# Gate logits of a mixture-of-experts block as nine further columns of two existing products

## The chip, the cores and the metric

One core of one Trainium2 chip. The metric is device time in microseconds of one execution of the whole program, inputs and weights in HBM, outputs back to HBM. Everything is float32 apart from two small bf16 one-hot products.

## The reference, cut to what matters

Sixteen images (36 patch tokens each) and sixteen texts (128 tokens each) are embedded into h of width 192, go through one linear-attention block with 12 heads, and then through a mixture of 8 experts:

```
h  = [image patches embedded ; text embedded]            # (16, 164, 192)
a  = causal linear attention over layernorm(h)           # elu+1 features, gate 1 + sigmoid(...)
h2 = h + norm_per_head(a) @ Wproj + bproj
x2 = (h2 - mean(h2)) / sqrt(var(h2) + 1e-5)
logits = x2 @ gate_w + gate_b ;  v = clip(x2 @ v_w + v_b, -3, 3)
top 2 of 8 logits -> softmax weights -> experts gelu(x2 @ w1 + b1) @ w2 + b2
out = h2 + weighted experts + features of a tridiagonal solve driven by v
```

The nine values per token (8 logits and v) are linear in x2, and x2 is a shifted and scaled h2.

## The kernel before, in words

The tokens lie in 24 tiles of 128 rows, three for each pair of batch entries: two text tiles and one with both images' rows. There are eight pairs. The program is written out by hand, one instruction stream for each engine, and semaphores order them; every engine and DMA queue works in order.

- *Head.* SyncE's queue loads patch weights and image windows (L313 to L317), ScalarE's queue the constants and the small tables (L439 to L448, with `small_in` counting them). VectorE builds the effective patch weights (L1171), folds squares of the windows (L1192) which ScalarE makes (L458), and makes statistics. TensorE does text rows (L768), patch products (L796), square sums (L792), thin bias sums (L804), weight products (L808 to L815), a filler `keep_clock` (L818; each call is one 384-column product of two records) and the value bias (L821). GpSimd clears row buffers (L388), after waiting for the folded squares, the square sums and the text. Here gates and normalization of the patches follow (L1202 to L1242).
- *Token stage.* For each tile normalized rows are transposed (L837), multiplied by `wtok` (L848: 192 value columns and 128 hidden gate columns) and by `wqk` (L858). VectorE takes values and gated hidden columns out of PSUM (`take_values`: L1297, L1300), TensorE transposes the latter (L866) and multiplies (L871).
- *Core.* 32 steps (two for each batch entry): score products (L926, L929), VectorE's mask (L1342), ScalarE's copy (L598), output products (L948, L953), head sums (L964), deviations (L616), reciprocal (L1369), spread (L975), normed outputs (L1380), output projection (`project_text` L986, `project_images` L993), residual (L1388, L1392), statistics (L1396, L1398), scales (`token_scales` L1404, L1406), normalized rows x2 (`token_norm` L634). From step 12 on the logits join: `token_transposes` (L1011) turn x2 into bank 6, ScalarE's `token_copy` (L642) takes it, `logits` (L1023, L1024) multiply by the gate weights into bank 7, and VectorE's `take_logits` (L1411) takes the result. There are 16 such groups, alternately of two text tiles and one image tile; ten lie in the core, six behind it, with fillers between them.
- *Choice.* `best` (L1417 and L1420) finds the two best of eight in 18 and then 6 tiles; gaps (L1482), one-hots (L1486, L1490), ranks (L1069, L1071), positions (L1502 to L1533). VectorE then waits for all stores of x2 (L1536) and builds pick matrices in four quarters (L1541 to L1546), which TensorE multiplies (L1080) after a filler of 14 calls (L1075). The lists start GpSimd's gathers (L418).
- *Order on SyncE's queue:* stores of six pairs (L328), w2 (L333, after all scores), b2 (L336), w1 (L339, after the last projections), stores of the last two pairs, later the solve and the output.
- *Experts.* 48 tiles of 128 tokens, L1104 to L1141 on TensorE, with ScalarE, VectorE and GpSimd beside it, then the planes are added to h (L1753) and written.

## Time and profile before

| | |
|---|---|
| median of three runs | 579.03 us (577.67 to 579.08) |
| the profiled execution | 579.36 us, its span 577.3 us |
| TensorE busy | 510.8 us (88%) |
| VectorE busy | 353.8 us (61%) |
| ScalarE busy | 300.6 us (52%) |
| GpSimd busy | 154.2 us (27%) |
| granted TensorE clock, mean | 0.974 |
| w2 load | 4608.0 KB, 15.0 us from issue to landing |
| w1 load | 4632.0 KB, 22.4 us from issue to landing |

The span goes from the first to the last instruction of the profiled execution. Busy times are shares of that span, not of the path; PE is TensorE (PEld its weight loads), DVE VectorE, ACT ScalarE, POOL GpSimd, SP SyncE, and a q behind one of these is its sequencer.
### The profile page before, as it was taken

What the parts mean: (1) busy time and instruction counts of PE and PEld (TensorE: products, weight loads), DVE (VectorE), ACT (ScalarE), POOL (GpSimd) and SP (SyncE); (2) the same over time, 40 slices, a digit from 0 to 9 for tenths busy, and PEclk for the clock granted to TensorE, in tenths of its full rate; (3) what the DMA queues carried; (4) which work ended last, traced back from release to release, by engine and by line L of the source; (5) the groups of instructions that cost most, each with busy time, mean ns of one, the idle gap of its engine ahead of it and who ended that gap; (6) DMA issues with size and microseconds to landing.
All of it is one profiled execution on the core that took longest, in us unless ns stands there. A gap on an engine that the chain in (4) does not pass through costs nothing.

```text
span 577.3 us, 12279 instructions
## 1 busy us (share of the span) xinstructions
PE 510.8 (88%) x4030; PEld 422.8 (73%) x4031; DVE 353.8 (61%) x1118; ACT 300.6 (52%) x737; POOL 154.2 (27%) x125
## 2 busy tenths in 40 slices
PE   3999888888888899999988889999999999999930
PEld 3999744445456677777655789999999999999930
DVE  2988846666467777777569845545672555445513
ACT  0063245667664566555330256767767766666610
POOL 0031111212010000000000135555555555656430
PEclk9999979999999999999999999999999999999985
DMA  8982000000000000000791013322224322223229
GB/s 301 379 300 90 1 1 0 1 1 2 0 1 3 2 22 23 23 23 22 291 428 55 8 28 47 49 43 41 41 44 47 48 44 41 41 41 48 36 23 301
DMA packets 30490, 42.38 MB, mean 73 GB/s; under 512 B 6054, under 2 KB 25804, under 8 KB 29996
## 3 DMA queue, kind: packets, MB, share of 16 engines
q1 hardware_dynamic: 17736, 27.98, 13.6%
q0 software_dynamic: 9216, 9.44, 11.4%
q10 hardware_dynamic: 3498, 4.46, 2.3%
q8 instruction: 21, 0.34, 0.3%
q14 instruction: 19, 0.16, 0.1%
HBM read 29.99 MB, written 11.87 MB: 72 GB/s over the span
## 4 chain that ended last, share of the span: by engine, by line
PE 64%; DVE 19%; DMA 6%; issue 5%; ACT 4%; SPq 0%; ACTq 0%; DVEq 0%; POOLq 0%
PE bank L1138 16%; PE bank L1112 5%; PE scores_ps L1112 5%; PE bank L1116 3%; PE scores_ps L1116 3%; PE bank L848 3%; PE scores_ps L796 3%; PE scores_ps L926 3%; DMA planes<-place_a,place_c 3%; DVE arena L1342 2%; DVE arena L1171 2%; DMA arena<-in_wpatch_dram 2%; PE bank L753 2%; PE bank L986 2%; DMA arena<-planes 1%
## 5 line engine op out<-in xcount | busy, mean ns | idle before, releaser
L1138 PE MATMUL bank<-arena,vx 128*128 x576 | 106.2, 334 | 0.0
L433 POOL DMA_INDIRECT planes<-place_a,place_c x48 | 77.9, 1623 | 89.9 <-ACT place_a L732 70.2
L1138 PEld LDWEIGHTS bank<-arena,vx 128*128 128x128 f32 x576 | 92.3, 190 | 5.7
L702 ACT ACTIVATE arena<-arena 128x1158 f32 x48 | 56.0, 1169 | 61.6 <-ACT vx L714 35.2
L418 POOL DMA_INDIRECT rows<-x_rows,place_c x48 | 47.9, 997 | 94.8 <-DVE place_c L1568 80.4
L1746 DVE TENSOR_TENSOR place_a<-bank,place_a 128x192 f32<-128x192 f32 x48 | 17.2, 358 | 79.2 <-PE bank L1138 64.9
L714 ACT ACTIVATE vx<-scores_ps,arena 128x128 f32<-128x128 f32 x144 | 39.8, 376 | 17.0 <-PE scores_ps L1116 16.9
L714 ACT ACTIVATE vx<-bank,arena 128x128 f32<-128x128 f32 x144 | 39.8, 375 | 15.4 <-PE bank L1116 14.5
L1342 DVE TENSOR_TENSOR arena<-scores_ps,cst 128x876 f32<-128x876 f32 x32 | 34.1, 1067 | 6.8 <-PE scores_ps L929 6.3
L1112 PE MATMUL scores_ps<-vx,arena 128*128 128x128 f32 x288 | 36.1, 275 | 0.0
L1112 PE MATMUL bank<-vx,arena 128*128 128x128 f32 x288 | 36.1, 275 | 0.0
L848 PE MATMUL bank<-place_c,arena 128*128 128x320 f32 (+1 forms) x96 | 32.6, 502 | 3.2 <-DVE arena L1300 3.2
L753 PE MATMUL bank<-cst,ones 128*128 128x384 f32 x94 | 34.3, 497 | 0.0
L1112 PEld LDWEIGHTS bank<-vx,arena 128*128 128x128 f32 x288 | 34.1, 192 | 0.0
L1112 PEld LDWEIGHTS scores_ps<-vx,arena 128*128 128x128 f32 x288 | 34.0, 192 | 0.0
L1369 DVE RECIPROCAL arena<-arena 64x164 f32<-64x164 f32 x16 | 18.7, 1170 | 24.9 <-ACT arena L616 24.9
L407 POOL TENSOR_TENSOR rows<-vx,place_a 128x360 f32<-128x360 f32 x8 | 6.4, 802 | 100.7 <-PE bank L953 82.0
L400 POOL TENSOR_TENSOR h<-h,attn_bias 128x576 f32<-128x576 f32 x8 | 12.4, 1553 | 69.5 <-DVE arena L1265 69.5
L926 PE MATMUL scores_ps<-rows,arena 32*128 32x256 f32 x192 | 22.6, 423 | 8.5 <-ACT arena L598 6.3
L1711 DVE COPY vx<-scores_ps 64x128 f32<-64x128 f32 x96 | 28.2, 294 | 1.4
L598 ACT ACTIVATE arena<-scores_ps 128x384 f32<-128x384 f32 x32 | 15.7, 490 | 23.4 <-DVE arena L1342 23.4
L1709 DVE COPY vx<-scores_ps 128x128 f32<-128x128 f32 x48 | 14.0, 292 | 22.6 <-issue 17.4
(301 smaller groups left out, 1079.3 us busy)
## 6 DMA issues: line engine op xcount, KB each, us to landing
arena<-in_w_dram SPq DMA_DIRECT2D x1, 4632.0 KB, 22.4
arena<-in_xwin_dram SPq DMA_DIRECT2D x2, 2304.0 KB, 29.6
arena<-in_w_dram SPq DMA_DIRECT2D x1, 4608.0 KB, 15.0
arena<-in_wpatch_dram SPq DMA_DIRECT2D x5, 864.0 KB, 13.6
planes<-zero SPq DMA_DIRECT2D x1, 2688.0 KB, 9.0
x_rows<-rows SPq DMA_DIRECT2D x8, 288.0 KB, 2.5
arena<-planes SPq DMA_DIRECT2D x4, 576.0 KB, 6.4
cst<-in_consts_dram ACTq DMA_DIRECT2D x1, 1050.0 KB, 10.5
```

What stands on the lines that cost most here:

```text
L418: pool.indirect_dma_start(out=xg[:, t % AHEAD, :], out_offset=None, in_=x2_rows, in_offset=bass.IndirectOffsetOnAxis(ap=from_row[:, t:t + ...
L433: pool.indirect_dma_start(out=planes, out_offset=bass.IndirectOffsetOnAxis(ap=to_row[:, t:t + 1].bitcast(U32), axis=0), in_=y2[:, t % 4, : ...
L702: A.activation(w1s[:, w, :], w1[:, ds(e * W1C, W1C)], ACT.Copy).then_inc(s["w1_copied"], 1)
L714: ins = A.activation(hT[:, w, 128 * c:128 * (c + 1)], bank[1 + 2 * w + c % 2][:, 128 * (c // 2):128 * (c // 2 + 1)], ACT.Gelu_apprx_tanh, ...
L753: nc.tensor.matmul(at[:, 0:384], ones[:, :], cst[:, 0:384], start=True, stop=True)
L848: ins = nc.tensor.matmul(bank[4 + n % 2][:, 0:TW], lhsT, wtok[at, f, :], start=late is None, stop=late is not None)
L926: nc.tensor.matmul(bank[r][:, 0:2 * NT], qk[at, 2 + c, q * L + NI:(q + 1) * L], qm[at, w, c, b].rearrange("p k n -> p (k n)"), start=True, ...
L1112: nc.tensor.matmul(bank[1 + 2 * w + c % 2][:, 128 * (c // 2):128 * (c // 2 + 1)], w1s[:, w, 128 * c:128 * (c + 1)], xgT[:, w, 0:128], star ...
L1116: last = nc.tensor.matmul(bank[1 + 2 * w + c % 2][:, 128 * (c // 2):128 * (c // 2 + 1)], w1s[lo:lo + 64, w, col:col + 128], xgT[lo:lo + 64 ...
L1138: last = nc.tensor.matmul(bank[5 + w][:, 0:D], hT[:, w, 128 * c:128 * (c + 1)], w2[:, c, ds(e0 * D, D)], start=c == 0, stop=c == FC - 1)
L1342: V.tensor_tensor(S[:, n % 2, :, 0:wide], scores_ps[:, :].rearrange("p (r n) -> p r n", r=STRIPS)[:, :, 0:wide], C("mask").unsqueeze(1).to ...
L1711: last = V.tensor_copy(xgT[lo:lo + 64, j % 2, 128:256], bank[0][64:128, 128:256])
```

## The change

`h` becomes `hx` with 201 columns a row. The head makes the gate weights less their column mean (the mean of h2 drops out), puts them as 9 columns behind `wtok`, and their product with Wproj and bproj as 9 columns behind `wp` and `bproj`. The token product gives h's share of the nine values (a small VectorE operation in `take_values` scales it back by the new `ln[:, 6]`), the output projection adds the attention's share through the residual, and three small VectorE operations in `token_scales` scale the sum and add the gate bias. Transposes, `token_copy`, `logits` and `take_logits` go. The best-of-eight search is one stretch of 21 tiles behind the last residual and one of 3. GpSimd's clearing no longer waits for the square sums.

```diff
+DX = D + NE + 1
+TX = TW + NE + 1
...
-        h = sb("h", [128, SLOTS, D])
+        hx = sb("hx", [128, SLOTS, DX])
+        h = hx[:, :, 0:D]
...
-        SMALL = 12
+        SMALL = 14
...
             pool.wait_ge(s["squares_folded"], 2 * (NK - 1))
-            pool.wait_ge(s["square_sums"], 1)
             pool.wait_ge(s["text_psum"], PAIRS)
             P.memset(p0[:, 0:zeroed], 0.0).then_inc(s["rows_cleared"], 1)
...
             for dst, src in ((table, "table"), (tb, "tok_b")):
                 act.dma_start(dst, a[src]).then_inc(s["table_in"], 16)
+            act.dma_start(gw[:, :, :], a["gate_w"]).then_inc(s["gate_in"], 16)
             for dst, src in ((wraw[:, :, :], "wattn"),
                              (lnwb[:, :], "lnwb"), (bqk0[:, :], "bqk"), (bvc0[:, :], "bv"), (wvT, "wv_t"), (wb2[:, :], "wb2"),
-                             (wp[:, :, :], "wproj"), (mnwb[:, :], "mnwb"), (bproj[:, :], "bproj"),
-                             (temp[:, 0:1], "temp"), (gw[:, :, :], "gate_w"),
+                             (wp[:, :, 0:D], "wproj"), (mnwb[:, :], "mnwb"), (bproj[:, 0:D], "bproj"),
+                             (wproj_t, "wproj_t"), (bproj_t[:, :], "bproj_t"), (temp[:, 0:1], "temp"), (gate_b[:, :], "gate_b"),
                              (spec[:, :, :], "spec")):
                 act.dma_start(dst, a[src]).then_inc(s["small_in"], 16)
...
             act.wait_ge(s["filled"], 1)
+            act.wait_ge(s["gate_products"], 1)
+            nc.scalar.activation(wp[:, :, D:DX], bank[7][:, 416:416 + GRP * (NE + 1)].rearrange("p (g n) -> p g n", g=GRP), ACT.Copy)
+            nc.scalar.activation(bproj[:, D:DX], bank[7][:, 440:440 + NE + 1], ACT.Copy).then_inc(s["gate_columns_ready"], 1)
...
-            nc.scalar.activation(wp[:, :, :].rearrange("p g n -> p (g n)"), bank[7][:, 0:GRP * D], ACT.Copy)
+            nc.scalar.activation(wp[:, :, :].rearrange("p g n -> p (g n)"), bank[7][:, 0:GRP * DX], ACT.Copy)
...
-                    act.wait_ge(s["x2T_psum"], 2 * i - 2)
                 A.activation(x2[:, i % 2, k], h[:, n, :], ACT.Identity, scale=ln[:, 1, n:n + 1], bias=ln[:, 2, n:n + 1]).then_inc(s["x2_ready"], 1)
-
-            def token_copy(g):
...
-                A.activation(x2T[0:DH, :, :].rearrange("p u n -> p (u n)")[:, 0:wide], src[0:DH, 0:wide], ACT.Copy).then_inc(s["x2T_taken"], 1)
...
-                    if step >= 12:
-                        token_copy(m - 6)
...
-            token_copy(LATE)
...
-            token_copy(LATE + 1)
-            token_copy(LATE + 2)
...
-            for g in range(LATE + 3, 2 * PAIRS):
-                token_copy(g)
...
+            pe.wait_ge(s["gate_in"], 16)
+            for f, rows_ in enumerate((128, 64)):
+                last = nc.tensor.matmul(bank[6][:, 400:400 + NE + 1], ones[0:rows_, :], gw[0:rows_, f, :], start=f == 0, stop=f == 1)
+            last.then_inc(s["gate_sums"], 1)
...
                     last.then_inc(s["square_sums"], 1)
+                    pe.wait_ge(s["small_in"], 16 * SMALL)
+                    pe.wait_ge(s["gate_weights_ready"], 1)
+                    for c in range(GRP + 1):
+                        for f, rows_ in enumerate((128, 64)):
+                            lhsT = (wproj_t[0:rows_, f, 128 * c:128 * (c + 1)] if c < GRP
+                                    else bproj_t[0:rows_, f:f + 1].to_broadcast([rows_, 128]))
+                            at = 416 + (NE + 1) * c if c < GRP else 440
+                            last = nc.tensor.matmul(bank[7][:, at:at + NE + 1], lhsT, wtok[0:rows_, f, TW:TX],
+                                                    start=f == 0, stop=f == 1)
+                    last.then_inc(s["gate_products"], 1)
...
+            pe.wait_ge(s["gate_columns_ready"], 1)
             for g in range(GRP):
-                last = nc.tensor.matmul(bank[6][:, 0:D], mnwb[:, 1:2].to_broadcast([128, 128]), wp[:, g, :],
+                last = nc.tensor.matmul(bank[6][:, 0:DX], mnwb[:, 1:2].to_broadcast([128, 128]), wp[:, g, :],
                                         start=g == 0, stop=g == GRP - 1)
             pe.wait_ge(s["turn_ready"], 1)
             for g in range(GRP):
-                last = nc.tensor.matmul(bank[7][:, D * g:D * (g + 1)], turn_w, wp[:, g, :], start=True, stop=True)
+                last = nc.tensor.matmul(bank[7][:, DX * g:DX * (g + 1)], turn_w, wp[:, g, :], start=True, stop=True)
             last.then_inc(s["attn_bias_sums"], 1)
...
-                ins = nc.tensor.matmul(bank[4 + n % 2][:, 0:TW], lhsT, wtok[at, f, :], start=late is None, stop=late is not None)
+                ins = nc.tensor.matmul(bank[4 + n % 2][:, 0:TX], lhsT, wtok[at, f, :], start=late is None, stop=late is not None)
...
-                if q >= 5:
-                    pe.wait_ge(s["x2T_taken"], min(q - 4, LATE))
...
-                if q >= 5:
-                    pe.wait_ge(s["logit_taken"], min(q - 4, LATE))
                 for g in range(GRP):
-                    last = nc.tensor.matmul(bank[7][:, 0:D], oT[:, g, :], wp[:, g, :], start=g == 0, stop=g == GRP - 1)
+                    last = nc.tensor.matmul(bank[7][:, 0:DX], oT[:, g, :], wp[:, g, :], start=g == 0, stop=g == GRP - 1)
                 last.then_inc(s["text_proj"], 1)
 
             def project_images(i):
                 pe.wait_ge(s["o_normed"], 2 * i + 2)
                 pe.wait_ge(s["scale_copied"], 2 * i + 2)
                 for g in range(GRP):
-                    last = nc.tensor.matmul(bank[5][:, 0:D], oTimg[:, i % 2, g, :], wp[:, g, :], start=g == 0, stop=g == GRP - 1)
+                    last = nc.tensor.matmul(bank[5][:, 0:DX], oTimg[:, i % 2, g, :], wp[:, g, :], start=g == 0, stop=g == GRP - 1)
                 last.then_inc(s["img_proj"], 1)
-
-            def token_transposes(g):
...
-                last.then_inc(s["x2T_psum"], 1)
-
-            def logits(g):
-                pe.wait_ge(s["x2T_taken"], g + 1)
-                if g < LATE:
-                    pe.wait_ge(s["text_res"], g + 4)
-                if g >= 1:
-                    pe.wait_ge(s["logit_taken"], g)
-                for j in range(2 - g % 2):
-                    at = (bank[7] if g < LATE else bank[2])[:, D + (NE + 1) * j:D + (NE + 1) * (j + 1)]
-                    nc.tensor.matmul(at, x2T[0:DH, j, 0:128], gw[0:DH, 0, :], start=True, stop=False)
-                    last = nc.tensor.matmul(at, x2T[0:DH + 1, j, 128:256], gw[0:DH + 1, 1, :], start=False, stop=True)
-                last.then_inc(s["logit_psum"], 1)
...
-                    if step >= 12:
-                        token_transposes(m - 6)
...
-                    if step >= 13:
-                        logits(m - 6)
...
             keep_clock(bank[1], 1)
             head_sums(B - 1)
             project_text(B - 2)
-            token_transposes(LATE)
-            keep_clock(bank[1], 3)
+            keep_clock(bank[1], 4)
             spread(B - 1)
-            logits(LATE)
+            keep_clock(bank[1], 1)
             project_text(B - 1)
             project_images(PAIRS - 1)
-            for g in range(LATE + 1, 2 * PAIRS):
-                token_transposes(g)
-                keep_clock(bank[3], 1)
-                logits(g)
-                keep_clock(bank[3], 2)
+            keep_clock(bank[3], 7)
...
+            dve.wait_ge(s["gate_in"], 16)
+            dve.wait_ge(s["gate_sums"], 1)
+            V.scalar_tensor_tensor(wtok[:, :, TW:TX], bank[6][:, 400:400 + NE + 1].unsqueeze(1).to_broadcast([128, 2, NE + 1]),
+                                   -1.0 / D, gw[:, :, :], ALU.mult, ALU.add).then_inc(s["gate_weights_ready"], 1)
...
+            V.tensor_tensor(ln[:, 6, :], ln[:, 3, :], ln[:, 0, :], ALU.mult)
...
+                V.scalar_tensor_tensor(hx[:, n, D:DX], bank[4 + n % 2][:, TW:TX], ln[:, 6, n:n + 1], attn_bias[:, D:DX], ALU.mult, ALU.add)
...
-                V.tensor_tensor(h[:, n, :], h[:, n, :], bank[7][:, 0:D], ALU.add).then_inc(s["text_res"], 1)
+                V.tensor_tensor(hx[:, n, :], hx[:, n, :], bank[7][:, 0:DX], ALU.add).then_inc(s["text_res"], 1)
...
-                V.tensor_tensor(h[:, 3 * i + 2, :], h[:, 3 * i + 2, :], bank[5][:, 0:D], ALU.add).then_inc(s["img_res"], 1)
+                V.tensor_tensor(hx[:, 3 * i + 2, :], hx[:, 3 * i + 2, :], bank[5][:, 0:DX], ALU.add).then_inc(s["img_res"], 1)
...
                 V.scalar_tensor_tensor(ln[:, 2, at], mv[:, at, 0], -1.0, ln[:, 1, at], ALU.mult, ALU.mult).then_inc(s["scale2_ready"], 1)
-
-            def take_logits(g):
-                n, count = 3 * (g // 2) + 2 * (g % 2), 2 - g % 2
-                dve.wait_ge(s["logit_psum"], g + 1)
-                V.tensor_copy(lg[:, n:n + count, :].rearrange("p s e -> p (s e)"),
-                              (bank[7] if g < LATE else bank[2])[:, D:D + (NE + 1) * count]).then_inc(s["logit_taken"], 1)
+                for n in range(3 * i, 3 * i + 3):
+                    ch.done(V.scalar_tensor_tensor(lg[:, n, :], hx[:, n, D:DX], ln[:, 1, n:n + 1], gate_b[:, :], ALU.mult, ALU.add))
+                ch.sync()
...
-                    if step >= 14:
-                        take_logits(m - 7)
...
             normed_outputs(B - 2)
             text_rows(B - 3)
-            take_logits(LATE - 1)
             head_scales(B - 1)
             text_rows(B - 2)
             token_scales(PAIRS - 2)
             normed_outputs(B - 1)
-            take_logits(LATE)
-            text_rows(B - 1)
-            image_rows(PAIRS - 1)
-            take_logits(LATE + 1)
-            token_scales(PAIRS - 1)
             ch.done(V.memset(vsel[:, :, :], 0.0))
             ch.done(V.tensor_copy(beforeb[:, :], C("before")))
             ch.done(V.memset(onesb[:, :], 1.0))
-            ch.sync()
-            take_logits(LATE + 2)
-            dve.wait_ge(s["logit_taken"], LATE + 2)
-            best(0, 3 * (PAIRS - 2))
-            for g in range(LATE + 3, 2 * PAIRS):
-                take_logits(g)
-            dve.wait_ge(s["logit_taken"], 2 * PAIRS)
-            best(3 * (PAIRS - 2), SLOTS)
+            text_rows(B - 1)
+            image_rows(PAIRS - 1)
+            best(0, 3 * (PAIRS - 1))
+            token_scales(PAIRS - 1)
+            best(3 * (PAIRS - 1), SLOTS)
...
+    arr["wproj_t"] = fold(np.pad(f["L0_attn_Wproj"].T, ((0, 0), (0, GRP * 128 - D))))
+    arr["bproj_t"] = fold(f["L0_attn_bproj"])
+    arr["gate_w"] = fold(np.concatenate([f["L0_ffn_gate_w"], f["L0_ffn_v_w"][:, None]], 1))
+    arr["gate_b"] = rep(np.concatenate([f["L0_ffn_gate_b"], f["L0_ffn_v_b"].reshape(1)]))
```

## Rows read from the trace of the kernel before

**Rows 1.** The page's chain that ended last, by engine
```profile
PE 64%; DVE 19%; DMA 6%; issue 5%; ACT 4%; SPq 0%; ACTq 0%; DVEq 0%; POOLq 0%
```

**Rows 2.** Timeline of the head (start us, us, engine, line, operation, [idle before])
```profile
18.42 9.90 ACTq L448 DMA_DIRECT2D spec<-in_spec_dram  x1
...
31.32 1.28 ACT L458 ACT_TABLE_LOAD   x1 [31.17 <-DMA arena<-in_xwin_dram]
...
36.80 12.44 DVE L1192 TENSOR_TENSOR rows<-rows 128x512 f32<-128x512 f32 x16
...
55.36 3.94 POOL L388 MEMSET rows<- 128x4608 f32 x1 [20.04 <-PE bank L792]
...
56.19 3.14 DVE L1213 TENSOR_SCALAR arena<-arena 128x6 f32<-128x6 f32 x1
...
66.41 0.17 DVE L1213 TENSOR_SCALAR arena<-arena 128x2 f32<-128x2 f32 x1
```

**Rows 3.** Timeline; window: busy PE, PEld, DVE, ACT, POOL; granted clock, DMA, GB/s
```profile
61.01 2.86 PE L804 MATMUL bank<-lnwb,place_b 128*128 128x1 f32 x20
...
66.09 3.39 PE L753 MATMUL bank<-cst,ones 128*128 128x384 f32 x10
...
71.51 0.68 PE L821 MATMUL bank<-cst,bvc 96*128 96x96 f32 x4 [2.03 <-DVE bvc L1246]
...
73.41:79.50 6.09, 5.90 (x15) 3.08 (x16) 1.01 (x5) 1.90 (x7) 1.40 (x1) 0.50 0.01 3
```

**Rows 4.** Chain in order of time (start us, us, what), token stage
```profile
119.47 0.26 DVE vx L1297
119.74 0.20 DVE arena L1300
```

**Rows 5.** Timeline of VectorE and the chain in order of time, core
```profile
180.87 1.07 DVE L1342 TENSOR_TENSOR arena<-scores_ps,cst 128x876 f32<-128x876 f32 x1
...
194.62 1.07 DVE L1342 TENSOR_TENSOR arena<-scores_ps,cst 128x876 f32<-128x876 f32 x1
...
209.04 1.07 DVE L1342 TENSOR_TENSOR arena<-scores_ps,cst 128x876 f32<-128x876 f32 x1
...
223.91 1.07 DVE L1342 TENSOR_TENSOR arena<-scores_ps,cst 128x876 f32<-128x876 f32 x1
...
248.94 0.32 PE bank L1023 x2
...
249.71 0.22 PE bank L1024 x2
```

**Rows 6.** Timeline of VectorE behind the core
```profile
286.00 0.18 DVE L1398 BATCH_NORM_AGGREGATE mv<-st 128x2 f32<-128x6 f32 x1
...
290.05 1.31 DVE L1417 MAX8 arena<-arena 128x8 f32<-128x8 f32 x18
...
293.98 0.17 DVE L1411 COPY arena<-scores_ps 128x9 f32<-128x9 f32 x1
...
300.54 0.20 DVE L1482 TENSOR_TENSOR wk<-arena 128x24 f32<-128x24 f32 x1
```

**Rows 7.** Timeline of SyncE's queue; the last store by tile; timeline of VectorE
```profile
278.21 0.49 SPq L333 DMA_DIRECT2D arena<-in_w_dram  x1
...
L328 SPq DMA_DIRECT2D x_rows<-rows x1: 377/377/377, 290.9 to 290.9; - x1
...
DMA to landing us min/median/max: 18.2/18.2/18.2
...
309.66 0.21 DVE L1533 CAST place_b<-place_b 128x96 f32<-128x96 int32 x1
309.90 0.76 DVE L1541 TENSOR_TENSOR rows<-place_b,cst 128x576 f32<-128x576 f32 x1
```

**Rows 8.** Timeline of TensorE, fillers and picks
```profile
302.57 9.19 PE L753 MATMUL bank<-cst,ones 128*128 128x384 f32 x28
...
325.25 2.92 PE L1080 MATMUL bank<-vx,rows 128*128 128x96 f32 x24 [0.88 <-DVE rows L1546]
```

57 lines of the change are left out of this document (15 added, 42 removed).

## The prediction

> **What bounds the kernel now.** I read the page's chain first. The chain that ended last is 64% TensorE, but that is mostly the expert loop behind 330 us, which the change leaves alone [rows 1]. So I took the stages that it touches, one by one, from the chain in order of time and from the timelines of the engines.
>
> The head (0 to 73 us) ends on a VectorE chain: a [128 x 6] subtraction-and-clamp took 3.14 us there, where the same line took 0.17 us later, because GpSimd was clearing 4608 columns (55.36 to 59.30) and both end together [rows 2]. TensorE has its filler of ten records from 66.09 to 69.48, then waits, and multiplies the value bias at 71.51. After that wait its granted clock is 0.50 (1.2 GHz) from 73.41 to 79.50 [rows 3].
>
> The token stage (74 to 156 us) is a loop in which each tile's two PSUM reads on VectorE lie on the chain [rows 4].
>
> The core (159 to 277 us): four mask steps (VectorE L1342 x4) take 13.75 us before the gate work joins (180.87 to 194.62) and 14.87 us with it (209.04 to 223.91) [rows 5].
>
> Behind the core the chain goes through the last five logit groups. VectorE is done with the last row's statistics at 286.18, but starts on the gap of the two best only at 300.54 [rows 6]. The reader should then look at what stands behind that: the line at 309.90 needs all normalized rows stored, and the last store was issued at 290.9 and landed 18.2 us later, at 309.1, because it queues behind two expert weight loads of 4.6 MB each (the table of the profile has them). The load of w2 was issued at 278.21, right behind the store of six pairs. VectorE came at 309.87, only 0.8 us after the landing [rows 7]. **This 0.8 us decides the forecast.**
>
> **The change, part by part.**
>
> *Head.* Removed: GpSimd's wait for the image square sums (L386). Its clearing of 3.94 us then starts when the squares are folded (36.80 + 12.44 = 49.24) and is over by 53.2, before the clamp. VectorE's chain is shorter by 3.1 - 0.17, say 3.0 us. Beside the clearing now lie 16 statistics of one input. No row has these two side by side; if they were blocked it would cost 3.9 us of which 3.0 was already paid, if not, 0. I take 0. The Trainium skill (SBUF — State Buffer, "Summary: rules for kernel authors") says that only a vector instruction in a two-port mode, or one with two SBUF inputs against a GpSimd read, is held by GpSimd, so a clearing costs the statistics nothing; by it the figure is 0 too, and no row here shows it.
>
> Added on TensorE: one sum of the gate weights and three gate products, 8 matmuls = 16 records, all thin. The thin ones of L804 took 2.86 us for 20 [rows 3], so 0.143 x 16 = 2.3 us, all on its in-order queue ahead of the filler. The filler (3.39 us, unchanged) ends at 71.8 instead of 69.48, and the value bias goes out at 71.8 instead of 71.51: VectorE, at 68.5 to 70, is no longer the one that is late. The stall on VectorE is thus worth nothing by itself, and the head is 0.3 us later. But TensorE no longer idles for 2.0 us, only for about 1.2 us before the first transposes. I take it that the clock stays at 2.4 GHz. The stretch at 0.50 held 5.90 us of matmuls, so at most 2.95 us come back; a part waits for ScalarE, I take 2.0. Head: -1.7 (bounds +0.3 and -2.7).
>
> Added on ScalarE's DMA queue: three loads and one brought forward (gate weights, transposed projection, its bias, gate bias), and two existing ones that now land in strided rows. The issue of the last load took 9.90 us and ended at 28.32, and the queue next waited for the image windows until 31.17 [rows 2]. Some 500 more row pieces of queue come to 2 to 4 us; the squares may start about 3 us later before VectorE's folding at 36.80 starves. Priced at 0, 1 us and a lost clock as the other end. The two thin ScalarE copies and VectorE's two small operations (0.1 to 0.2 us each) are covered, since TensorE is late.
>
> *Token stage.* 24 more VectorE operations, 9 columns from PSUM. In the chain 192 columns cost 0.26 us and 128 columns 0.20 us, that is 0.94 ns a column [rows 4]; 9 columns: 0.20 - 119 x 0.00094 = 0.09 us, and all three of a group are ahead of the `sg` product that TensorE transposes: 24 x 0.09 = 2.1 us. Products 329 wide instead of 320: 8 ns a record, about four on the chain in each of eight rounds, 0.25. Stage: +2.35 (bounds: 1.2 if half of them fall into waits, 3.8 at 0.15 each).
>
> *Core.* Out: 10 transposition groups, 10 logit groups, their 10 ScalarE copies and 10 VectorE copies, and the waits of head sums and text projections on them. One two-tile logit group is 0.99 us on the chain [rows 5]. From step 13 to 28 the odd-to-even steps shrink back to the earlier pattern: four periods of 14.87 become 13.75, 4.4 us. Step 29 loses a 0.99 us group, and step 31 has the text projection 0.4 us sooner. Against this, 14 text and 7 image projections of 201 columns, 0.03 us each (0.6), and three more 9-column operations in each of `token_scales`: 0.35 us in an even-to-odd step, where VectorE is just in time, but TensorE has over 1 us to spare behind it; 0.2 in all. Core: -5.0 (bounds -4.0 and -5.8).
>
> *Behind the core.* The last projections end as before (the filler of 4 is 0.2 us longer than transposes and 3). Statistics 286.4; the best of 21 tiles at 3.93 / 18 = 0.218 us each, 4.6 us; scales and three logit rows 0.9; three more tiles 0.7: the gap starts at 292.6 instead of 300.54, **7.9 us earlier** [rows 6]. Yet VectorE now stands before the store wait. w2 still goes out right behind the store of pair six, and from there to the last landing are 309.1 - 278.2 = 30.9 us of queue that the change does not touch (the second-last and last row groups are late or early behind w1 alike). So of the 7.9 us only the 0.8 counts, plus what head, stage and core move the issue of w2.
>
> *TensorE before the picks.* Its filler of 14 (9.19 us) now ends some 6 us before the first picks, and it has sat idle 4 us before the ranks. After 3.9 us that held only 0.7 of matmuls the clock was at 0.50, and it came back after 6.1 us of work [rows 3]. The last quarter of the picks took 2.92 us, after 0.88 of waiting for VectorE [rows 8]; at half clock the first takes 5.8, and the next three give back 0.88 each: +0.4.
>
> **Sum:** -1.7 + 2.35 - 5.0 - 0.8 + 0.4 = -4.8 us (rounded). Against the profiled execution (579.36 us, span 577.3) 574.6; it lies 0.33 us above the median of the runs, 579.03, from which I get **574.2 us**.
>
> **Rivals.**
> - *The clock falls at 72 us all the same* (idle of 1.2 us and a sparse start). For: it fell there before. Against: the long idle is filled. +2.0: 576.2. With the ScalarE queue late by a second such blocked issue, +1 more: 577.2.
> - *The core doesn't get shorter*: another wait takes the place of the logit groups (VectorE with its longer `token_scales`). For: masks follow without idle time there. Against: 13.75 us was reached with all but three small operations of it. Then head and stage leave +0.65, less 0.8, plus 0.4: 579.3, no change.
> - *The stores don't decide* (the queue gets through sooner): VectorE goes on at 309.87 - 7.9 - 4.35 = 297.6 instead of 304.7, 7.1 us more, and the 0.4 isn't lost: 566.7. Against: the queue is full from 278 to 309 us.
> - *Slower: TensorE stays at 1.2 GHz through the picks.* In the idle time that the store wait makes, the clock falls; if it isn't back within the first quarter, the 96 records need 4 x 5.84 = 23.4 us beginning at 308.7, to 332.1, where they would end at 323.7: +8.4, 582.6. It decides once the slow state lasts longer than some 10 us; rows 3 show 6.1, with TensorE nearly always busy as it would be here. The Trainium skill (TensorE: Matmul & The Clock Gate, "HAM oscillation — how this bites in real kernels") has the rule against this change, that each idle gap sets the engine back to half its clock; by it alone the first quarter is slow and the cost is the 0.4 above.
>
> **How the numbers follow.** Forecast 0.52; clock falls at 72 us 0.20, with the late queue 0.05; stores don't decide 0.05; core not shorter 0.10; picks slow 0.08. A measurement of this kernel can tell about 0.3% (1.7 us) from no change. Faster by more: 0.52 + 0.20 + 0.05 + 0.05 = 0.82; within: 0.10; slower: 0.08. Low end: forecast with the cheap ends of stage and core, 574.2 - 1.2 - 0.8 - 1.0 (clock) = 571.2. High end: the dear stage on top of the lost clock, 577.7, drawn out to 578.6 to take in part of the third case.
>
> **What would show it.** Right: an idle time of about 7 us on VectorE ahead of L1541's line, ended by the store; w2 issued near 273.8; clamp 0.17 us; clock 1.00 from 73 to 80 us; four core steps in about 13.9 us. Wrong: no such idle time (then nearer 567), four steps still at 14.9, a clock of 0.50 near 75 us or through all picks, or a token stage longer by over 4 us.

## The result, and the profile after

The kernel after takes **581.27 us** (median; 579.76 to 582.53), the kernel before 578.74 in the same comparison: ratio **1.0039, 95% interval 1.0022 to 1.0057**. It is slower by 0.4%, where 574.2 us was forecast and slower had a chance of 0.08. The profiled execution of after is 581.5 us with a span of 579.5, 2.2 more than before's.

The span by stages. Each border is the start of one line of VectorE that both kernels have; "forecast" are the terms of the prediction's sum.

| stage | before us | after us | change | forecast |
|---|---|---|---|---|
| start to values of the first tiles | 79.47 | 82.74 | +3.27 | -1.7 |
| to the first mask of the core | 79.79 | 81.16 | +1.37 | +2.35 |
| core, first to last mask | 111.42 | 107.24 | -4.18 | -5.0 |
| last mask to the descriptors (L1541, now L1493) | 39.22 | 37.80 | -1.42 | -0.8 |
| picks, to the first expert's copy | 23.00 | 23.01 | 0 | +0.4 |
| to the first expert's product | 8.61 | 10.19 | +1.58 | 0 |
| 48 expert tiles | 212.08 | 212.46 | +0.38 | 0 |
| to the first final addition, and to the end | 23.71 | 24.90 | +1.19 | 0 |

Head, timeline of TensorE in after (columns as in [rows 3]):
```profile
53.89 1.84 PE L787 MATMUL bank<-ones,rows 128*128 128x1 f32 x16
55.59 1.32 PE L797 MATMUL bank<-place_c,place_a 128*128 128x9 f32 x8
56.84 0.91 PE L797 MATMUL bank<-place_c,bproj_t 128*128 128x9 f32 x4
57.69 7.55 PE L801 MATMUL bank<-arena 128*128 128x193 f32 x36
65.08 3.16 PE L809 MATMUL bank<-lnwb,place_b 128*128 128x1 f32 x20
...
72.72 4.13 PE L744 MATMUL bank<-cst,ones 128*128 128x384 f32 x10
76.69 0.58 PE L827 MATMUL bank<-cst,bvc 96*128 96x96 f32 x4
```
The same 36 patch records took 6.15 us in before, here 7.55; the filler starts at 72.72, not 66.09, and only behind it the value bias goes out, at 76.69 (before 71.51, [rows 3]). The windows of this stretch say why (busy PE, PEld, DVE, ACT, POOL; granted clock, DMA share, GB/s):
```profile
53.00:57.00 4.00, 4.00 (x33) 3.92 (x31) 2.80 (x29) 0.00 (x0) 0.84 (x4) 1.00 0.00 0
57.00:61.00 4.00, 4.00 (x16) 3.95 (x17) 3.25 (x12) 1.84 (x4) 0.00 (x0) 0.57 0.00 0
61.00:67.00 6.00, 6.00 (x40) 5.91 (x39) 4.81 (x25) 0.29 (x1) 0.00 (x0) 1.00 0.00 0
67.00:74.00 7.00, 7.00 (x26) 6.33 (x26) 3.52 (x18) 1.66 (x5) 0.00 (x0) 0.53 0.01 2
74.00:83.00 9.00, 7.19 (x30) 4.26 (x29) 2.25 (x8) 3.60 (x10) 1.34 (x1) 0.99 0.01 2
```
TensorE's clock falls twice to 1.2 GHz while the profile has the engine busy for all of 53 to 74 us. From 74 on it is at 2.4 GHz, as forecast; the fall only came earlier. VectorE, whose clamp (the 128x6 subtraction, now L1179) takes 0.17 us, stands idle for the value bias (timeline of VectorE):
```profile
73.04 0.14 DVE L1213 TENSOR_TENSOR bvc<-bank,bvc 96x2 f32<-96x2 f32 x1
...
77.37 0.36 DVE L1218 COPY bv<-bank 128x192 f32<-128x192 f32 x1 [3.85 <-PE bank L827]
78.17 0.34 DVE L1231 TENSOR_SCALAR arena<-hx,mv,ln 128x128 f32<-128x128 f32 x1 [0.43 <-DVE bv L1218]
```
The core is the regular pattern that was forecast: masks of the same kind 13.8 us apart to the end (timeline of VectorE, answering to [rows 5]):
```profile
199.34 1.07 DVE L1310 TENSOR_TENSOR arena<-scores_ps,cst 128x876 f32<-128x876 f32 x1
...
213.17 1.07 DVE L1310 TENSOR_TENSOR arena<-scores_ps,cst 128x876 f32<-128x876 f32 x1
...
227.00 1.07 DVE L1310 TENSOR_TENSOR arena<-scores_ps,cst 128x876 f32<-128x876 f32 x1
```
Behind it, the choice is done 8.9 us sooner (291.64 against 300.54, [rows 6]), and the store wait takes it back (timeline of VectorE, then SyncE's queue, then the chain in order of time):
```profile
291.64 0.20 DVE L1434 TENSOR_TENSOR wk<-arena 128x24 f32<-128x24 f32 x1
...
301.08 0.21 DVE L1485 CAST place_b<-place_b 128x96 f32<-128x96 int32 x1
308.94 0.76 DVE L1493 TENSOR_TENSOR rows<-place_b,cst 128x576 f32<-128x576 f32 x1 [7.65 <-DMA x_rows<-rows]
```
```profile
277.77 0.49 SPq L337 DMA_DIRECT2D arena<-in_w_dram  x1
```
```profile
291.79 17.03 DMA x_rows<-rows
```
The load of w2 goes out at 277.77 and the last store lands at 308.82: 31.05 us, in before 30.9 [rows 7]. Of VectorE's lead of 8.9 us, 7.65 us have become idle time.

### The profile page after: what moved, and what is told of

Same layout as the page of the kernel before. It is cut to its first block, busy times and chain, and to the rows that moved or that the text cites. A ratio compares the mean times of both kernels' runs of the same rounds, so it can differ in the third digit from the quotient of the medians.

```text
span 579.5 us, 11967 instructions
## 1 busy us (share of the span) xinstructions
PE 498.8 (86%) x3890; PEld 413.0 (71%) x3891; DVE 355.9 (61%) x1151; ACT 294.1 (51%) x723; POOL 152.8 (26%) x125
## 4 chain that ended last, share of the span: by engine, by line
PE 60%; DVE 20%; DMA 8%; issue 6%; ACT 4%; SPq 0%; DVEq 0%; POOLq 0%; ACTq 0%
PE bank L1100 18%; PE scores_ps L1074 6%; PE bank L1074 6%; DVE arena L1310 4%; PE scores_ps L1078 4%; PE bank L1078 4%; PE scores_ps L801 3%; PE bank L854 3%; DMA x_rows<-rows 3%; DVE arena L1133 2%; DMA arena<-in_wpatch_dram 2%; PE scores_ps L932 2%; DVE arena L1337 2%; DMA arena<-planes 1%; DVE rows L1328 1%
## 5 line engine op out<-in xcount | busy, mean ns | idle before, releaser
L854 PE MATMUL bank<-place_c,arena 128*128 128x329 f32 (+1 forms) x96 | 31.4, 483 | 4.1 <-DVE arena L1268 4.1
L403 POOL TENSOR_TENSOR hx<-hx,attn_bias 128x576 f32<-128x576 f32 x8 | 11.9, 1484 | 80.0 <-DVE arena L1232 80.0
L744 PE MATMUL bank<-cst,ones 128*128 128x384 f32 x78 | 29.0, 519 | 0.0
```

What stands on the lines that cost most here:

```text
L744: nc.tensor.matmul(at[:, 0:384], ones[:, :], cst[:, 0:384], start=True, stop=True)
L854: ins = nc.tensor.matmul(bank[4 + n % 2][:, 0:TX], lhsT, wtok[at, f, :], start=late is None, stop=late is not None)
```

## The experiments

All of them in one table: median, ratio to before with its interval, and from the one profiled execution of each the stretches before the first mask in which TensorE's granted clock was 0.50 (rounded out to whole us), the start of the first norms and of the first mask, and the time from the last mask to the descriptors.

| kernel | us | ratio | clock at 0.50 | norms | mask | to descriptors |
|---|---|---|---|---|---|---|
| before | 578.74 | 1 | 72-80 | 72.76 | 159.26 | 39.22 |
| before_again | 579.55 | one run | 63-71 | 73.72 | 158.03 | 39.22 |
| clear_early | 579.13 | 0.9976 (0.9957-0.9996) | 63-71 | 73.77 | 158.09 | 39.23 |
| before_w1_last | 578.79 | 0.9999 (0.9987-1.0012) | 64-69, 74-79 | 72.50 | 158.16 | 39.23 |
| thin_added2 | 584.46 | 1.0080 (1.0064-1.0097) | 56-64, 70-74, 80-84 | 77.77 | 163.37 | 39.21 |
| thin_again | 583.89 | 1.0074 (1.0053-1.0094) | 56-64, 70-74, 87-91 | 77.96 | 163.61 | 39.21 |
| wide_added | 586.29 | 1.0103 (1.0069-1.0137) | 57-65, 71-78 | 80.99 | 165.32 | 39.22 |
| thin_apart | 581.50 | 1.0038 (1.0024-1.0052) | 67-71 | 74.51 | 158.81 | 39.20 |
| after | 581.27 | 1.0039 (1.0022-1.0057) | 57-61, 67-75 | 78.17 | 163.90 | 37.80 |
| after_again | 580.02 | 1.0019 (1.0006-1.0033) | 65-73 | 76.44 | 162.18 | 37.68 |
| gate_split | 578.84 | 0.9999 (0.9982-1.0016) | 66-73 | 76.47 | 162.20 | 38.01 |
| bias_first | 579.49 | 1.0006 (0.9989-1.0023) | 65-76 | 73.41 | 162.43 | 37.97 |
| rows_out | 578.69 | 0.9992 (0.9971-1.0013) | 56-64, 70-74, 80-85 | 78.38 | 164.43 | 37.59 |
| stores_aside | 580.56 | 1.0022 (1.0010-1.0034) | 58-63, 69-73, 79-83 | 76.80 | 164.98 | 37.85 |
| w1_last | 572.45 | 0.9869 (0.9850-0.9887) | 56-64, 70-75, 80-85 | 78.40 | 166.74 | 30.18 |
| three_moves | 569.10 | 0.9824 (0.9804-0.9844) | 67-82 | 74.89 | 162.91 | 29.97 |
| three_moves_fill | 569.56 | 0.9835 (0.9818-0.9851) | 67-71 | 74.26 | 160.00 | 30.20 |

The two theories to begin with: the gain behind the core is swallowed by the store wait, and the head is longer because TensorE's queue and its clock got worse. A third question was the price of the 24 new operations in the token stage.

### The store wait

**stores_aside**: the last two stores of normalized rows on ScalarE's queue.
```diff
-            for i in range(PAIRS - 2, PAIRS):
-                store_rows(i)
...
+            for i in range(PAIRS - 2, PAIRS):
+                act.wait_ge(s["x2_ready"], 3 * (i + 1))
+                act.dma_start(x2d[:, 3 * i:3 * i + 3, :], x2[:, i % 2]).then_inc(s[f"x2_stored{i % 2}"], 16)
             act.wait_ge(s["gap_ready"], 1)
```

> Kernel after, but the last two stores of normalized rows go out on ScalarE's queue. Theory (the 7.9 us that the choice wins is swallowed by the store wait; in the profile of after VectorE waits 7.65 us there, until 308.94): the stores land within some 5 us of their issue near 291.5, VectorE starts on the descriptors near 301.3 to 302, and the time is 5.5 to 7.5 us below that of after: 574 to 576 us, ratio to before 0.992 to 0.996. Rival (the two loads of 4.6 MB hold the DMA engines themselves, so a store lands late on any queue): the wait stays over 5 us and the time stays within 1 us of after, 580.5 to 582.

My theory failed here. The stores, by tile, in stores_aside (count, first and last start, then landing):
```profile
L682 ACTq DMA_DIRECT2D x_rows<-rows x2: 383/389/395, 291.4 to 292.9; - x2
...
DMA to landing us min/median/max: 17.1/17.4/17.7
```
On a queue with nothing else in it a store issued at 291.4 still took 17 us, and VectorE waited 7.5 us. What makes the store late is not that it stands behind the load in one queue: a load under way delays it from another queue as well. The Trainium skill (Trainium Kernel Development and Optimization, "Key Constraints") says that the queues share the 16 DMA engines and that a second one only saves issue time; by that rule, the trace agrees. It adds that they interleave, and the trace agrees there too. DMA packets from 296 to 304 us in stores_aside, by queue (packets, MB, share of 16 engines; q1 is SyncE's, q10 ScalarE's):
```profile
q1 hardware_dynamic: 94, 3.48, 106.9%
q10 hardware_dynamic: 93, 0.07, 2.6%
```
The counts are those of one packet each in turn, but a packet of the load held 37 KB and one of the stores 0.75 KB. So only 93 of the stores' 800 packets passed in these 8 us. From 305 to 309.5 us, with the bulk of the load through, 698 followed.

**w1_last**: so the load of w1 must not be under way when the stores go out.
```diff
-            sp.dma_start(w1, a["w1"]).then_inc(s["w1_in"], 16)
             for i in range(PAIRS - 2, PAIRS):
                 store_rows(i)
+            sp.dma_start(w1, a["w1"]).then_inc(s["w1_in"], 16)
```

> Kernel after, but the load of w1 (4.6 MB) is issued behind the last two stores of normalized rows, not ahead of them. The run with the stores on ScalarE's queue still saw them land 17.4 us after issue, at the end of the weight load, and VectorE wait 7.5 us, so another queue was no way around. Theory (the load already under way keeps the DMA engines full, whatever queue a store is on; issued later it can't): the stores land by 297, behind w2 alone (issued 277.8, landed after 15), the wait before the descriptors is under 0.5 us, they start near 301.5, and w1 lands near 309, before anyone reads it. Time 5 to 7.5 us below after (574 to 576.5), or 4 if TensorE's picks become late or lose clock. Rival (something else, such as the read of w1 on ScalarE, is then late and eats it): VectorE's wait is gone, but the first expert's products start within 2 us of after.

The theory held, with two figures off. The timeline of VectorE in w1_last, and the last stores by tile:
```profile
303.90 0.21 DVE L1485 CAST place_b<-place_b 128x96 f32<-128x96 int32 x1
304.14 0.76 DVE L1493 TENSOR_TENSOR rows<-place_b,cst 128x576 f32<-128x576 f32 x1
```
```profile
L332 SPq DMA_DIRECT2D x_rows<-rows x2: 377/377/377, 287.2 to 294.6; - x2
...
DMA to landing us min/median/max: 6.3/9.6/12.9
```
There is no idle time before the descriptors any more. The stores landed at 300.1 and 300.9, not by 297: w2 went out at 280.59 here, and behind it stands b2's load of 768 KB, which landed at 299.3 and which I had left out. VectorE came at 304.1, so 3.2 us were to spare. From the last mask to them it is 30.18 us, 7.62 less than in after, in a profile whose masks come late for the reason of the next section. By the medians it is 8.8 us below after (581.27) and 7.6 below after_again, more than the 5 to 7.5 expected; 1.6 us of the difference to after's profile lie at the first expert, a draw of the clock (see after_again). w1 landed 17.6 us after its issue at 295.03, at 312.6; the first expert's copy came 23.01 us behind the descriptors, in the others after 23.00 to 23.16.

**before_w1_last**: the same move in before.

> Kernel before, with only the load of w1 moved behind the last two stores. Theory (the 6.9 us that w1_last gained over after is the work that the choice in one stretch had already saved, let through): here VectorE reaches the descriptors late anyway (0.8 us behind the store), so the move alone is worth 0 to 1 us: ratio 0.998 to 1.000, mask of the last step to descriptors 38.4 to 39.2 us (before 39.22, after 37.80, w1_last 30.18). Rival (the move is a gain of its own, for instance less DMA traffic beside the choice): 3 us or more below before.

Worth nothing (0.9999; 39.23 us from the last mask to the descriptors). The choice in one stretch saves 9.0 us up to the descriptors once the move lets it through (39.22 against 30.18). Alone, the first gives 1.4 us there and the move nothing.

### The head

**thin_added2**: before, with after's additions to TensorE's queue, which nothing reads, and VectorE's wait for the first of them (its line is not printed here).
```diff
+            for f, rows_ in enumerate((128, 64)):
+                last = nc.tensor.matmul(bank[6][:, 400:400 + NE + 1], ones[0:rows_, :], ones[0:rows_, 0:NE + 1], start=f == 0, stop=f == 1)
+            last.then_inc(s["gate_sums"], 1)
...
                     last.then_inc(s["square_sums"], 1)
+                    for c in range(GRP + 1):
+                        for f, rows_ in enumerate((128, 64)):
+                            at = 416 + (NE + 1) * c if c < GRP else 440
+                            nc.tensor.matmul(bank[7][:, at:at + NE + 1], ones[0:rows_, :], ones[0:rows_, 0:NE + 1], start=f == 0, stop=f == 1)
```

> Kernel before, with nothing added but 8 thin products (16 records) of 9 columns of ones at the places in TensorE's queue where after has its gate products, and VectorE's wait for the first of them; no one reads them. Theory (TensorE's queue and its clock made the head longer): the clock falls to 0.50 somewhere between 56 and 66 us and is low for 3 to 9 us before the value bias, which before had not; the first norms start 3 to 5.5 us later than 72.76; time 1.5 to 4.5 us above before, ratio 1.003 to 1.008. Rival (the head of after is late because of what the new products wait for, the loads or ScalarE's two copies): the first norms start at most 1 us later, and the time is within 1 us of before.

> The kernel thin_added2 once more, beside wide_added on the same chip. Theory: ratio 1.006 to 1.010 again; a fall of the clock between 56 and 67 and another by 74, first norms between 76.5 and 78.5. Rival (one execution's bad luck): norms below 75.5 and a ratio below 1.005.

Both held, the first at the upper end of its range: 1.0080 and 1.0074, that is 4.3 to 4.6 us for 16 records which I had priced at 2.3 us of queue and 0.3 us of time. In the profiles, thin_added2 is 5.5 us above before, 4.1 of it ahead of the first mask and 1.4 in the tail, of which the last section speaks. The profile of thin_added2 has 57 to 64 at low clock with TensorE busy throughout:
```profile
57.00:64.00 7.00, 7.00 (x26) 6.92 (x26) 6.92 (x15) 1.58 (x2) 3.35 (x4) 0.56 0.00 0
```

**wide_added**: the same, each record 192 columns wide.
```diff
-                            nc.tensor.matmul(bank[7][:, at:at + NE + 1], ones[0:rows_, :], ones[0:rows_, 0:NE + 1], start=f == 0, stop=f == 1)
+                            nc.tensor.matmul(bank[7][:, 256:448], ones[0:rows_, :], cst[0:rows_, 0:192], start=f == 0, stop=f == 1)
```

> As thin_added2 (kernel before with 16 records added to TensorE's queue in the head, read by no one), but each record 192 columns wide in place of 9. Theory (it is thin records, between which the engine is busy by the profile but does little, that make the clock fall): the 12 records take 1.8 to 2.1 us at full clock (18 of 193 columns took 3.2), no fall of the clock before 60, the 36 patch records take 6.15 us, the first norms start 2.3 to 3.5 us later than before (72.5 to 73.7), and the time is 2 to 3.5 us above before: ratio 1.003 to 1.006, below the 1.008 of the thin ones although there is more to multiply. Rival (any added work in this queue costs so much): the clock falls in the same place, norms at 77 or later, ratio 1.008 or more.

My theory of thin records fell: with wide ones the clock falls in the same place (57.4), and the kernel is no faster (1.0103; the intervals overlap). What was left of the theory is the place: with 12 more records right behind the 16 square sums the clock had fallen by 59 us in all executions but those of bias_first and after_again.

**thin_apart** and **gate_split** put the 12 records 18 patch records further on, in thin_added2 and in after:
```diff
+                if g == PAIRS - 1:
                     for c in range(GRP + 1):
```

> As thin_added2 (kernel before with 16 thin records added), but the 12 added ones stand between the last two patch products (18 records later), as in gate_split. wide_added has shown that the width of the added records does not matter: it was 586.3 us, with the fall at 57.7. Theory (what matters is that they stand right behind the 16 thin records of the square sums; in the three kernels that had 18 patch records between, the clock never fell before 65 us): no fall before 62, the two groups of 18 patch records take 3.2 us each, not 8.6 to 8.9 together, the first norms start at 75 to 76.5, not 77.8 to 78.0, and the ratio is 1.003 to 1.006, not 1.0074 to 1.008. Rival (place does not matter, gate_split was luck): a fall near 57 to 60, norms near 77.8, ratio 1.007 or more.

> Kernel after, but the three gate products (12 thin records) stand between the last two patch products, not right behind the 16 thin records of the text square sums. Theory (28 thin records in a row, 53.9 to 57.7, are what made the clock fall to 0.50 at 57.4): with the run broken in two by 18 wide records the first fall is gone, L801's last records take 6.15 us again, not 7.5, and the first norms start about 1.3 us earlier than 78.17; the second fall at 67.7 may stay. Time 0.5 to 1.5 us below after. Rival (the fall depends on how much thin work there is in all, not on its order): the clock falls at some other place by 60 us and the time is that of after within 0.5 us.

Timeline of TensorE in thin_apart:
```profile
53.77 1.84 PE L795 MATMUL bank<-ones,rows 128*128 128x1 f32 x16
55.47 3.20 PE L805 MATMUL bank<-arena 128*128 128x193 f32 x18
58.51 1.87 PE L802 MATMUL bank<-ones 128*128 128x9 f32 x12
60.31 3.22 PE L805 MATMUL bank<-arena 128*128 128x193 f32 x18
```
The theory held: both groups of patch records at full speed, the first mask at 158.81 in place of 163.4 to 163.6, and the cost halved, to 1.0038. (The norms were even earlier than I had given.) It is not only the profiled executions: the mean granted clock was 0.967 to 0.969 in all eight of thin_added2 and thin_again, and 0.969 to 0.974 in the ten of thin_apart. Over all runs, the clock had fallen by 59 us in 7 of 9 executions with the records right behind the square sums, in none of 4 with the 18 between, in none of 4 without added records. gate_split is 1.2 us below after_again, with intervals that overlap, and 2.4 below after: likely a gain, not shown by itself. That its fall at 66 remained was to be expected, since before_again has one at 63 as well. What about that place trips the clock stays open.

**clear_early**: before, without GpSimd's wait.
```diff
-            pool.wait_ge(s["square_sums"], 1)
```

> Kernel before, with nothing changed but that GpSimd no longer waits for the image square sums ahead of its clearing. Head, theory: the clearing lies beside statistics, the clamp takes 0.17 us instead of 3.14, the value bias goes out at 69.5 instead of 71.51 behind the unchanged filler, the first norms start 1.7 to 2.3 us earlier, and the clock no longer falls at 72.6; 1.5 to 3 us by the start of the core. Head, rival: the clock falls anyway and the gain by the first mask is under 1 us. Tail, theory (in after, GpSimd's third last scatter starts 2.6 us after the one before it has landed, with an instruction load on the DMA queue between; its program is one wait shorter, which moves the place where it loads): here too the step from the last expert product taken to the first final addition is 13.4 to 13.8 us, in before 12.34. Tail, rival (the rows 201 wide make it): 12.3. Time 0.5 us above to 2 us below before.

The clamp took 0.17 us, as in after, and VectorE was ready for the value bias at 68.9. It got the product at 73.32, since the clock fell at 63, so that the filler ended at 72.6. The first mask came at 158.09, in before_again at 158.03: the wait was worth nothing there. The runs as a whole were faster by 0.24% (0.04 to 0.43), which I can't place in the profile. It may come from executions in which the clock falls late, as in the first profile of before, where TensorE did wait for VectorE; that is not shown. For the tail the theory fell, see below.

**bias_first**: in after, the value bias ahead of the filler.
```diff
-            keep_clock(bank[3], 5)
             pe.wait_ge(s["value_bias"], 1)
             for k in range(2):
...
             last.then_inc(s["value_bias_turned"], 1)
+            keep_clock(bank[1], 5)
```

> Kernel after, but TensorE multiplies the value bias ahead of its ten filler records in the head, not behind them. Theory (the filler of 4.13 us, started at 72.72 in place of 66.09, has turned from cover into the last thing before the first norms at 78.17): the first norms start 3 to 3.8 us earlier, near 74.5 to 75.2, and the time is 2.5 to 3.8 us below after: 577.5 to 579 us. Rival (the filler is what brings the clock back; with the transposes among it TensorE is no sooner through the start of the token stage): the first norms are earlier, but the second group of tiles is less than 1 us earlier and the time is that of after within 1 us.

The time, 579.49, lies between the two; in mechanism the rival was nearer. The norms are 4.8 us earlier than in after (73.41), but TensorE then stood in its filler until 77.4 and began the transposes there, so that the values of the first tiles came 1.5 us sooner only. Even these 1.5 us are no gain of the order: bias_first had no fall at 57, and after_again, without one either, has its values at 81.01 and its first mask at 162.18, here 81.24 and 162.43. The filler had to become shorter as well (three_moves).

**after_again** and **before_again**: what varies between executions of one kernel?

> Kernel after once more, unchanged. Read for what varies between executions. Theory (the place where TensorE's clock falls is not set by the kernel's order alone: the same queue showed the fall at 57.0, 58.8 and 56.9 us in three kernels equal up to there): the time is 580 to 582.5 us again; core 107.2 us from first to last mask and 37.8 to 38.0 from there to the descriptors, both within 0.2; the first norms anywhere from 76.5 to 78.5; the fall at 333.8 and the late scatter in the tail each present or not. Rival (all is set by the kernel): norms at 78.17 and the first mask at 163.9 within 0.2.

> Kernel before once more, unchanged, for the same question. Theory: first norms at 72.5 to 74, with the fall of the clock somewhere between 62 and 80; core 111.42 within 0.1; last mask to descriptors 39.2 within 0.1. The tail (last expert product to first final addition) 12.3 or 13.3 to 13.8: if the longer one turns up here, it is not of the change. Rival: everything as in the first profile of before within 0.2.

The theory held, but for norms at 76.44 where I had given 76.5 at the least. Before's clock fell at 63, not at 72, in its second execution (windows of before_again, to compare with [rows 3]):
```profile
62.00:73.00 11.00, 11.00 (x44) 9.06 (x44) 8.59 (x42) 3.24 (x8) 0.00 (x0) 0.69 0.01 1
73.00:79.50 6.50, 5.01 (x23) 2.67 (x23) 3.23 (x13) 2.45 (x9) 1.40 (x1) 1.00 0.01 3
```
and after_again had no fall at 57. The core was 107.18 and 111.37 us, within 0.06 of the first profiles. The +1.58 us at the first expert's product is such a draw too: TensorE at 0.50 for some 3 us from 333, present in before_again, clear_early and thin_apart, absent in before, w1_last and stores_aside. It is not of the change.

### The 24 operations of the token stage

**rows_out**: after without them.
```diff
-                V.scalar_tensor_tensor(hx[:, n, D:DX], bank[4 + n % 2][:, TW:TX], ln[:, 6, n:n + 1], attn_bias[:, D:DX], ALU.mult, ALU.add)
...
+            V.memset(hx[:, :, D:DX], 0.0)
```

> Kernel after without the 24 operations of 9 columns in the token stage; the nine columns of every token row start at 0, so the token's own part of the gate logits is left out. Theory (each stands on the chain of its tile at 0.06 us net: the stage from the second group of tiles to the first mask is 1.37 us longer in after than in before): that stretch is 1.0 to 1.6 us shorter than the 81.16 us of after, and the time 0.5 to 1.7 us below after. Rival (the wider products, 329 columns in place of 320, make the stage longer): less than 0.5 us.

w1_last had the same clock pattern up to there (the table), so the two can be compared by stage: from the values of the first tiles to the first mask 82.42 us with the operations, 80.02 without, 2.40 us for 24, 0.10 each. Against thin_added2 (79.77, before's token stage with nearly the same falls) 0.25 us are left for the wider products. The expected 1.0 to 1.6 us below after's 81.16 came out as 1.14, but by luck: after's first round is a shorter one, for which see the next section. By the medians it is 1.3 to 2.6 us below after_again and after.

### All together

**three_moves**: after with w1 last, the value bias ahead of a filler of one call, and the gate products split off. **three_moves_fill**: four calls of filler more.
```diff
+            keep_clock(bank[3], 4)
             pe.wait_ge(s["value_bias"], 1)
...
-            keep_clock(bank[1], 5)
+            keep_clock(bank[1], 1)
```
(The first line is three_moves_fill alone, the last two stand against bias_first.)

> Kernel after with w1 behind the last stores, the value bias multiplied ahead of the filler and that filler cut from ten records to two, and the gate products between the last two patch products. Theory (the three costs are in different stages and add up; w1 -8.9 us by the medians, -6.9 by the profile; each of the other two -1.8 and -2.4 by the medians): first norms at 72 to 74.5 us, last mask to descriptors 30.2, time 566.5 to 570.5, ratio 0.979 to 0.985. Rival (the clock falls whatever the order, and without the filler it stays low in the first token rounds): the first norms are early but the first mask is no sooner than the 162.2 of gate_split; time 571 to 573, as w1_last.

> As three_moves, with eight filler records again in the 3.34 us in which TensorE waited for the value bias there (69.5 to 72.9). Theory (that idle time kept the clock at 0.50 from 67.9 to 81.7, so that the first token rounds ran at half speed): the clock is back at 1.00 by 76, the start of the second group of tiles comes 0.8 to 2 us sooner after the first norms (5.8 in place of 6.80), and the time is 0.5 to 1.5 us below three_moves: 567.5 to 568.7, ratio 0.980 to 0.982. Rival (the filler ends later than VectorE is ready, or the clock falls anyway): 569 to 570.5.

three_moves is the fastest median, 569.1 us, **1.8% below before** (1.6 to 2.0) and below both kernels. Its first mask came no sooner than in gate_split: with 3.34 us of idle time before the value bias the clock was low from 67 to 82, as the rival had it, and the time held all the same. It is 0.45% below w1_last, with intervals that don't overlap; which of the two head moves makes that isn't separated. With the filler back the low stretch is over at 71 and the first mask comes at 160.0, the earliest with the gate columns in it, but the median is not lower: the two intervals overlap. That profiled execution is the fastest of its four (567.34 against 569.40 to 569.75), so the 160.0 speaks for itself alone.

## Why the prediction was wrong

- **Head, -1.7 forecast, +3.3 measured: the step that failed.** It is the term "0.3 us later": 16 records at 0.143 us on TensorE's queue, hidden by the 2.0 us that it had to spare. In after the filler starts 6.63 us later (72.72, before 66.09). The records are 2.7 us of it, near their price. The other 3.9 us are old records that now ran at 1.2 GHz, 1.4 in the patch products and 2.6 from there to the filler, and no term of the sum was for that. The first norms start 5.41 us later. thin_added2 shows that it is the queue: the same records in before, read by no one, move the norms to 77.77 and cost 4.3 to 4.6 us; 18 records further on they cost half (thin_apart).
  The second term, 2.0 us back from a clock that stays up for the first tiles, came out in the pair of profiles (norms to values: 4.57 us, before 6.71; 5.41 less 2.14 is the stage's 3.27), but it rested on one draw. I took over one execution's fall of the clock, at 73.41 behind an idle time of 2.0 us, and explained it by that idle time. In the three other executions of before's TensorE queue (before_again, clear_early, before_w1_last) it fell at 63 to 65, without such an idle time; in two of them nothing was low at 73 that could be won back, in the third it fell once more at 75. The rival with the fall at 72 was priced by the same mistaken place.
  Right were the clamp of 0.17 us, worth nothing, and the clearing beside the statistics, at no cost (they took 4.24 us, in before 4.25 without it). The loads added to ScalarE's queue, priced at 0, moved VectorE's folding by 0.1 us (36.90, before 36.80).
- **Token stage, +2.35: right in its price; +1.37 measured.** An operation costs 0.10 us in place of 0.09, the width 0.25. From the third tile's values to the first mask after takes 74.99 us and before 72.59, +2.40 (rows_out 72.87). The first round is 1.03 us shorter (6.17 against 7.20), and that I had not foreseen. Timelines of GpSimd and VectorE in before, then of VectorE and GpSimd in after:
```profile
82.10 1.40 POOL L400 TENSOR_TENSOR h<-h,attn_bias 128x576 f32<-128x576 f32 x1 [6.14 <-DVE arena L1265]
82.42 1.45 DVE L1309 SCALAR_TENSOR_TENSOR arena<-arena 128x328 f32<-128x328 f32 x1 [0.39 <-ACT arena L536]
```
```profile
85.58 0.50 DVE L1277 SCALAR_TENSOR_TENSOR arena<-arena 128x328 f32<-128x328 f32 x1
85.64 1.64 POOL L403 TENSOR_TENSOR hx<-hx,attn_bias 128x576 f32<-128x576 f32 x1 [4.33 <-DVE arena L1232]
```
  VectorE's operation took 1.42 to 1.69 us in the eleven executions in which GpSimd's addition had started before it (all eight of before's token stage, and w1_last, stores_aside and rows_out), and 0.50 us in the six in which it started 0.01 to 0.06 us ahead. In these seventeen executions the gain goes with who comes first; no experiment sets the order by itself.
- **Core, -5.0: right in mechanism, 0.8 too much.** 13.83 us for four steps where about 13.9 was forecast, which is 4.2 us over the four periods. The last steps, which were to add 1.4 us against 0.8 of dearer operations, gave nothing net. The core is 4.1 to 4.2 us shorter whichever profiles of the two orders are paired.
- **Behind the core: right, and for the stated reason.** The choice is 8.9 us sooner (7.9 forecast), the store wait of 7.65 us eats it, and 31.05 us from the issue of w2 to the last landing are the 30.9 of before. Of the 1.42 us gained, 0.7 are the margin before the wait (0.8 forecast); 0.9 are that w2 goes out 6.63 us behind the last mask, in before 7.53, which I had not forecast. w2 went out at 277.77, not 273.8: the head came 5.0 us and the core 0.8 us above the forecast, the token stage 1.0 and this last term 0.9 below.
- **Picks, +0.4: nothing.** TensorE was at 0.50 from 306 to 316, yet the stage is 23.01 us long, before 23.00: before's first two quarters ran partly cold too. The rival of cold picks is out.
- **The start and the end of the experts, 0 forecast, +3.2 measured.** 1.6 us are the clock's fall at 333, a draw; 1.2 are the tail, for which see the last section.

The range was too narrow since no case in it let the head become longer by more than 1.3 us, although the change adds 16 records to the queue that ends it.

## What to carry to other kernels

Time won ahead of a wait is worth only what the wait lets through: look for what is late next, and move that in the same change (here a load of 4.6 MB issued before a store that someone waits for; 0.4% slower became 1.3% faster by one line). A second queue did not get the store past the load. One profile shows one draw of the clock; take a second of the same kernel before you put a gain on a stretch at low clock, and price added matrix records in a queue without slack by an experiment, not by their width. Where a filler stands before the last product of a stage, ask whether it still ends before its successor is ready.

## What the hardware did that I had not expected

- TensorE's clock fell while the engine was busy in all of 57 to 61 us (4.00 of 4.00 us) and with patch products of 193 columns in the queue. The Trainium skill (TensorE: Matmul & The Clock Gate, "HAM oscillation — how this bites in real kernels") tells of falls through idle gaps; here is one without any that the profile shows, and 192 columns in place of 9 did not prevent it.
- A store on an empty queue took 17.1 to 17.7 us to land behind loads of 4.6 MB that had been issued 6.0 and 12.6 us before on another (stores_aside), although the two queues took turns: 93 packets of 0.75 KB against 94 of 37 KB in 8 us.
- An operation of VectorE that takes 0.50 us took 1.42 to 1.69 us when GpSimd's addition had started just before it (by 0.02 to 0.35 us).
- In the tail one scatter of GpSimd starts late (timeline of GpSimd in after):
```profile
545.73 1.57 POOL L436 DMA_INDIRECT planes<-place_a,place_c  x1 [3.01 <-ACT place_a L723]
551.79 1.55 POOL L436 DMA_INDIRECT planes<-place_a,place_c  x1 [4.49 <-DMA planes<-place_a,place_c]
```
  These two are 6.1 us apart, the others 4.2 to 4.6, and an instruction load of 0.02 MB crosses the DMA engines at 549; in before it does so at 545 and the step is 4.3 us. The delay is in after, after_again, gate_split, bias_first, w1_last, but also in thin_added2 (6.4 us), whose GpSimd program is that of before, and not in clear_early, which lacks its wait. So the wait taken out of GpSimd's program is not the cause; what is stays open. The stretch from the last expert product to the first final addition is 13.54 us with it, 12.34 in before.
